# Layer 1's values and queries in another place of TensorE's order, doubled queries copied by DMA, one residual moved to VectorE

## What was changed

V1.0 and Q1x.r are projected right after K1x.0, ahead of T1.a; V1.1 and Q1x.1 right after the first scores. Q1y.r and Q1y.1 are projected no more: four DMA transfers on SyncE's queue copy them from the x queries, with the halves of the partitions exchanged. Output group 1 no longer has its residual added on TensorE: VectorE adds it from PSUM into y. Group 3's opening product goes ahead of the last mix. Banks and semaphores follow.

```diff
-    + [("Q1x.h", 1, "act"), ("Q1y.h", 4, "act"), ("K1x.0", 3, "keys"), ("T1.a", 6, "act"), ("T1.b", 5, "dve")]
-    + [("K1y.a", 2, "act"), ("K1y.b", 4, "dve"), ("Q1x.r", 7, "act"), ("Q1y.r", 6, "act"), ("V1.0", 7, "dve"), ("V1.1", 5, "dve")]
+    + [("Q1x.h", 1, "act"), ("Q1y.h", 4, "act"), ("K1x.0", 3, "keys"), ("V1.0", 0, "dve"), ("Q1x.r", 7, "keys")]
+    + [("T1.a", 6, "act"), ("T1.b", 5, "high"), ("K1y.a", 2, "act"), ("K1y.b", 4, "high"), ("V1.1", 5, "dve"), ("Q1x.1", 6, "act")]
...
# SyncE
+            for half, (name, cols) in enumerate((("Q1x.r", slice(P, HALF)), ("Q1x.1", slice(HALF, N)))):
+                sp.wait_ge(taken[FILLS[FILL_AT[name]][2]], taken_by(name))
+                for first in (0, P // 2):
+                    sp.dma_start(q1_t["y"][first:first + P // 2, cols], q1_t["x"][P // 2 - first:P - first, cols])\
+                        .then_inc(queries_moved[half], DMA)
...
# TensorE
             project("K1x.0")
+            pe.wait_ge(centred, 2)
+            project("V1.0")
+            project("Q1x.r")
             pe.wait_ge(x1_made[1], 1)
             turn_x1("a")
...
+            pe.wait_ge(taken["dve"], taken_by("V1.0"))
             score_keys(0, "x", 0, 2)
             score_keys(0, "y", 0, 2)
...
             score_keys(0, "y", 2, HT).then_inc(l1_scored, 1)
-            project("Q1x.r")
-            project("Q1y.r")
-            pe.wait_ge(taken["act"], taken_by("Q1x.r"))
-            project("V1.0")
             project("V1.1")
+            project("Q1x.1")
             for g in range(1, PAIRS):
                 pe.wait_ge(l1_masked, 2 * g)
-                if g == T:
-                    pe.wait_ge(taken["act"], taken_by("Q1y.1"))
+                if g in (2, T):
+                    pe.wait_ge(queries_moved[g // T], 2 * DMA)
                 score1(g)
-                if g in (1, 2):
-                    name = f"Q1{'xy'[g - 1]}.1"
-                    wait_bank(name)
-                    project(name)
...
-            project_later(1)
+            pe.wait_ge(l1_masked, UNITS - 1)
+            pe.wait_ge(l1_normed, 2)
+            project_out(1, 1)
             turn_inverse(3)
+            pe.wait_ge(taken["dve"], taken_by(f"W{UNITS - 2}.1"))
+            pe.wait_ge(inputs_biased, 6)
+            open_sum(1, 3)
             mix(T - 1, 0)
             mix(T - 1, 1)
-            project_later(2)
-            project_later(3)
+            open_sum(1, 2)
+            pe.wait_ge(l1_normed, 3)
+            context_terms(1, 2, ctx_t[:, 1, cols_of(GROUPS[2])], True)
+            pe.wait_ge(l1_normed, 4)
+            context_terms(1, 3, ctx_t[:, 1, cols_of(GROUPS[3])], True)
...
# VectorE
             normalise(0, 3)
+            take_v("V1.0")
             take_turned_x1("b")
             take_keys("K1y.b", k1_t["y"][:, 2 * P:HALF])
...
                 if g == 0:
-                    take_v("V1.0")
                     take_v("V1.1")
...
             copy_turned(UNITS - 1)
+            add_residual(1)
             take_stats(1, 1, 0, GROUPS[1])
...
# ScalarE
             for g in range(PAIRS + 1):
-                if g in (1, 2):
-                    w = "xy"[g - 1]
-                    take_queries(f"Q1{w}.1", q1_t[w][:, HALF:N])
...
                     exp1(2 * g)
+                    exp1(2 * g + 1)
                     if g == 0:
-                        take_queries("Q1y.r", q1_t["y"][:, P:HALF])
-                    exp1(2 * g + 1)
+                        take_queries("Q1x.1", q1_t["x"][:, HALF:N])
```

More of the change, by code:

```diff
@@ L92 @@
 TURNS, MIX1, LAST = (5, 7, 4), 6, 0
-LAST_OUT = 5
 def turned_group(g):
     return [name for u in (2 * g - 2, 2 * g - 1) for name in (f"W{u}.0", f"W{u}.1")]
-FIRST = {1: "Q1x.1", 2: "Q1y.1", 10: "R0", 12: "O1.0", 14: "R1"}
+FIRST = {10: "R0", 12: "O1.0", 14: "R1"}
 IN_TURN = [name for g in range(1, PAIRS + 1) for name in [FIRST.get(g)] + turned_group(g) if name]
@@ L106 @@
 IN_TURN.append("R3")
+LAST_OUT = TURNS[IN_TURN.index(f"W{UNITS - 2}.1") % 3]
 def taker(name):
@@ L127 @@
     + [(name, TURNS[(len(IN_TURN) - 4 + n) % 3], taker(name)) for n, name in enumerate(IN_TURN[-4:-1])]
-    + [(LAST_TURNED, LAST + 3, "dve"), ("O1.1", LAST + 1, "norm"), ("R3", TURNS[(len(IN_TURN) - 1) % 3], "act"), ("O1.2", LAST + 2, "norm"), ("O1.3", LAST_OUT, "norm")]
+    + [(LAST_TURNED, LAST + 3, "dve"), ("O1.1", LAST + 1, "dve"), ("R3", TURNS[(len(IN_TURN) - 1) % 3], "act"), ("O1.2", LAST + 2, "norm"), ("O1.3", LAST_OUT, "norm")]
 )
@@ L248, in before @@
             n = IN_TURN.index(name)
-            return IN_TURN[n - 3] if n >= 3 else ("V1.1", "V1.0", "K1y.b")[n]
+            return IN_TURN[n - 3] if n >= 3 else ("V1.1", "Q1x.r", "K1y.b")[n]
         a_loaded, b_loaded, c_loaded, x_loaded = (sem(f"{n}_loaded") for n in "abcx")
@@ L254, in build @@
         stored = sem("stored")
+        queries_moved = [sem(f"queries_moved{i}") for i in range(2)]
         zeros_made, consts_made = sem("zeros_made"), sem("consts_made")
@@ L259, in build @@
         filled = sem("filled")
-        taken = {"dve": sem("dve_took"), "act": sem("act_took"), "keys": sem("act_took_keys")}
+        taken = {"dve": sem("dve_took"), "act": sem("act_took"), "keys": sem("act_took_keys"), "high": sem("dve_took_high")}
         l0_scored, l0_clipped, l0_exped = sem("l0_scored"), sem("l0_clipped"), sem("l0_exped")
@@ L367, in project_out @@
                 name = f"O{layer}.{part}"
-                for t in range(HT):
-                    mm = pe.matmul(bank_of(name)[:, t * P:(t + 1) * P], ctx_t[:, 0, t * P:(t + 1) * P], w_t[f"O{layer}"],
-                                   start=True, stop=True)
+                for i, t in enumerate(range(*tiles_of(layer, part))):
+                    mm = pe.matmul(bank_of(name)[:, i * P:(i + 1) * P], ctx_t[:, t // HT, t % HT * P:(t % HT + 1) * P],
+                                   w_t[f"O{layer}"], start=True, stop=True)
                 mm.then_inc(filled, 1)
@@ L432, in mix @@
                         pe.wait_ge(taken["dve"], taken_by("V1.1"))
-                        pe.wait_ge(taken["act"], taken_by("Q1y.r"))
+                        pe.wait_ge(taken["act"], taken_by("Q1x.1"))
                     if qt == HT:
@@ L462, in turn_inverse @@
                 mm.then_inc(filled, 1)
[L464 to L473, removed]
             pe.wait_ge(zeros_made, 1)
@@ L550, in _ @@
             project("K1y.a")
-            pe.wait_ge(taken["dve"], taken_by("T1.b"))
+            pe.wait_ge(taken["high"], taken_by("T1.b"))
             project("K1y.b")
@@ L555, in _ @@
             pe.wait_ge(taken["act"], taken_by("K1y.a"))
+            pe.wait_ge(taken["dve"], taken_by("V1.0"))
             score_keys(0, "x", 0, 2)
             score_keys(0, "y", 0, 2)
-            pe.wait_ge(taken["dve"], taken_by("K1y.b"))
+            pe.wait_ge(taken["high"], taken_by("K1y.b"))
             score_keys(0, "x", 2, HT)
             score_keys(0, "y", 2, HT).then_inc(l1_scored, 1)
-            project("Q1x.r")
-            project("Q1y.r")
-            pe.wait_ge(taken["act"], taken_by("Q1x.r"))
-            project("V1.0")
             project("V1.1")
+            project("Q1x.1")
             for g in range(1, PAIRS):
                 pe.wait_ge(l1_masked, 2 * g)
-                if g == T:
-                    pe.wait_ge(taken["act"], taken_by("Q1y.1"))
+                if g in (2, T):
+                    pe.wait_ge(queries_moved[g // T], 2 * DMA)
                 score1(g)
-                if g in (1, 2):
-                    name = f"Q1{'xy'[g - 1]}.1"
-                    wait_bank(name)
-                    project(name)
                 if g == 10:
@@ L620, in take_turned_x1 @@
                 dve.wait_ge(filled, filled_by(name))
-                dve.tensor_copy(x_t1[:, first * P:last * P], bank_of(name)[:, 0:(last - first) * P]).then_inc(taken["dve"], 1)
+                dve.tensor_copy(x_t1[:, first * P:last * P], bank_of(name)[:, 0:(last - first) * P]).then_inc(taken["high"], 1)
             def take_keys(name, target):
@@ L626, in take_keys @@
                 dve.tensor_scalar(target, bank_of(name)[:, 0:(last - first) * P], b_col[name.split(".")[0]], None, ALU.add)\
-                   .then_inc(taken["dve"], 1)
+                   .then_inc(taken["high"], 1)
             def make_clip_mask(kt, count):
@@ L674, in scale_pair, with add_residual @@
                 dve.tensor_tensor(target, bank[:, mix_bank(p), :], norm_row[:, p % 2, :], ALU.mult).then_inc(l0_scaled, 1)
[L676 to L681, removed]
+            def add_residual(part):
+                name = f"O1.{part}"
+                tiles = slice(*GROUPS[part])
+                dve.wait_ge(filled, filled_by(name))
+                dve.wait_ge(inputs_biased, 5 + part)
+                dve.tensor_tensor(y[:, tiles, :], bank_of(name)[:, 0:(tiles.stop - tiles.start) * P].rearrange("p (t f) -> p t f", f=P),
+                                  x_bo[:, tiles, :], ALU.add).then_inc(taken["dve"], 1)
```

(9 more changed lines are left out.)

## The program it belongs to

```python
# layer 0, per head
scores = clip((q @ k.T) / sqrt(32), -10, 10)
attn = softmax(where(adj == 0, -10, scores))
out0 = layernorm(attn @ v @ Wo.T + bo + x) * gamma + beta
x = layernorm(x + out0)
# layer 1, per head
scores = where(adj == 0, -inf, (q @ k.T) / sqrt(32))
out1 = nan_to_num(softmax(scores)) @ v @ wo.T + bo
x = layernorm(x + out1)
```

## The kernel as it stood

| | |
|---|---|
| time, median of 3 runs | 154.5 us (154.33 to 172.94) |
| the profiled execution's own time | 154.31 us |
| its span on the slowest core (core 5) | 152.5 us; the 8 cores 149.8 to 152.5 us |
| TensorE busy | 143.8 us, 94% |
| VectorE busy | 126.6 us, 83% |
| ScalarE busy | 121.8 us, 80% |
| L751, masked maximum, VectorE | 32 of 1221 ns |
| L761, copy of a half unit, VectorE | 32 of 684 ns |
| L936, exponential, ScalarE | 32 of 1139 ns |
| layer 1's first scores (L403) in the chain | 2.02 us at 72.90 us |
| scores of a later pair (L403) in the chain | 1.07 us |

### Profiler output for the unedited kernel

One profiled execution on the slowest core, in us unless ns is written; L12 is line 12 of the kernel. 1 busy time (PEld: TensorE's weight loads), 2 busy tenths in 40 slices (PEclk: granted clock), 3 DMA queues, 4 the chain that ended last, 5 costly groups with the idle time before them and its releaser, 6 DMA issues.

```text
span 152.5 us, 4203 instructions; the slowest of 8 cores (149.8 to 152.5 us)
## 1 busy us (share of the span) xinstructions
PE 143.8 (94%) x1690; PEld 85.7 (56%) x1690; DVE 126.6 (83%) x239; ACT 121.8 (80%) x212; POOL 78.0 (51%) x59
## 2 busy tenths in 40 slices
PE   6999999999999899985999999999999999999990
PEld 2654222233456465753566567666676768666980
DVE  0269899999997999795478996989898989999763
ACT  3259999999989999887077998888889885888922
POOL 5530299999573694973999999910020000151100
PEclk9999999999999999999699999999999999999999
DMA  4999939189991000000000000000000000002002
GB/s 146 153 118 163 161 73 214 61 93 139 148 158 25 4 0 4 0 0 2 4 0 0 0 6 2 4 0 0 4 0 0 4 0 4 0 4 71 4 0 69
DMA packets 6787, 7.02 MB, mean 46 GB/s; under 512 B 240, under 2 KB 5360, under 8 KB 6768
## 3 DMA queue, kind: packets, MB, share of 16 engines
q0 software_dynamic: 4208, 4.19, 21.1%
q1 hardware_dynamic: 2560, 2.56, 6.3%
HBM read 10.42 MB, written 0.52 MB: 72 GB/s over the span
## 4 chain that ended last, share of the span: by engine, by line
PE 78%; ACT 8%; DVE 8%; issue 4%; DVEq 0%; ACTq 0%
PE bank L423 17%; PE bank L318 10%; PE bank L403 10%; PE bank L443 10%; PE bank L342 9%; PE bank L360 7%; PE bank L303 6%; PE bank L477 2%; ACT stage L936 2%; ACT ring L915 2%; PE bank L376 2%; PE bank L300 2%; ACT norm_row L921 2%; DVE stats L698 1%; PE bank L385 1%
## 5 line engine op out<-in xcount | busy, mean ns | idle before, releaser
L751 DVE CUSTOM_DVE_ANT_0 stage<-bank,bias_mask 128x1024 f32<-128x1024 f32 x32 | 37.9, 1221 | 7.7 <-PE bank L403 4.2
L936 ACT ACTIVATE stage<-stage,row_max 128x1024 f32<-128x1024 f32 x32 | 36.3, 1139 | 0.0
L423 PEld LDWEIGHTS bank<-ident,stage 128*128 128x128 f32 x256 | 27.7, 140 | 11.3 <-ACT stage L936 8.5
L423 PE MATMUL bank<-ident,stage 128*128 128x128 f32 x256 | 32.6, 277 | 0.9 <-ACT stage L936 0.3
L915 ACT ACTIVATE ring<-stage 128x1024 f32<-128x1024 f32 x32 | 32.2, 1044 | 0.7 <-DVE stage L657 0.7
L1076 POOL TENSOR_SCALAR bias_mask<-bias_mask 128x1024 bf16<-128x1024 bf16 x8 | 29.0, 3629 | 4.2 <-DVE x_tok L738 3.6
L946 ACT ACTIVATE ring<-bank 128x512 f32<-128x512 f32 x32 | 19.1, 596 | 8.7 <-PE bank L423 8.6
L761 DVE COPY ring<-bank 128x512 f32<-128x512 f32 x32 | 20.8, 684 | 0.3 <-PE bank L423 0.2
L1133 POOL TENSOR_TENSOR norm_row<-inv_sum,ones 128x128 f32<-128x128 f32 (+2 forms) x4 | 2.5, 613 | 35.4 <-DVE inv_sum L768 35.4
L657 DVE SCALAR_TENSOR_TENSOR stage<-bank,clip_mask 128x1024 f32<-128x1024 f32 x16 | 18.8, 1215 | 1.7 <-PE bank L318 1.3
L403 PE MATMUL bank<-k1x_t,q1x_t 32*128 32x512 f32 (+1 forms) x68 | 19.0, 643 | 0.0
(11 more groups left out here) (102 smaller groups left out, 177.7 us busy)
## 6 DMA issues: line engine op xcount, KB each, us to landing
bias_mask<-adj POOLq DMA_DIRECT2D x1, 2048.0 KB, 17.6
clip_mask<-adj_t POOLq DMA_DIRECT2D x3, 512.0 KB, 11.0
c_in<-pack_c SPq DMA_DIRECT2D x1, 704.0 KB, 7.7
x_tok<-x SPq DMA_DIRECT2D x1, 512.0 KB, 3.9
a_in<-pack_a SPq DMA_DIRECT2D x1, 387.5 KB, 3.0
b_in<-pack_b SPq DMA_DIRECT2D x1, 384.0 KB, 4.9
clip_mask<-adj_t POOLq DMA_DIRECT2D x2, 128.0 KB, 6.0
clip_mask<-adj_t POOLq DMA_DIRECT2D x1, 256.0 KB, 6.4
```

The source lines that it names most:

```text
L423: mm = pe.transpose(bank_of(name)[:, t * P:(t + 1) * P], stage[:, u % STAGE, (HT * c + t) * P:(HT * c + t + 1) * P], ident[:, :])
L751: dve.tensor_tensor_reduce(out=stage[:, u % STAGE, :], in0=bank[:, 2 * (u % 2):2 * (u % 2) + 2, :].rearrange("p h n -> p (h n)"), in1=bias ...
L936: act.activation(stage[:, u % STAGE, :], stage[:, u % STAGE, :], ACT.Exp, bias=row_max[:, u:u + 1], scale=-1.0, accum_out=row_sum[:, u:u + ...
```

## Expected

TensorE was taken as the limit most of the time, with VectorE limiting the stretch before the first context product. From 154.5 us, 2.1 for work and 1.4 for clock gave 151.0, stated as 151.2 us; range 150.2 to 153.0.

## On the chip

New time over old: 0.973, so faster.

The changed kernel took 150.22 and 150.28 us, the kernel before 154.33 and 154.5 us: ratio 0.973, 95% interval 0.9688 to 0.9772, about 4.2 us faster. Two further executions of each kernel were slow (170.6 us, with cores of one die at a mean granted clock of 0.82, against 172.9 and 174.3 us before); the forecast has no term for them, and they are left out of the ratio and of all that follows, though they lift the changed kernel's median over all four to 160.43 us.

What follows compares the result with a forecast made beforehand.

Steps and rivals of the forecast that it cites:

- 0.35 us charged for overfilling the gap: Before the second half's transposes: V1.0 (1.02 us) and Q1x.r (0.8) exceed TensorE's idle 1.46 us by about 0.35 us.
- a tail said to cancel: At the end: TensorE loses a 0.2 us opening product, VectorE gains a 0.4 us addition, partly hidden by a 0.2 us wait.
- 0.2 us kept back for a clock that might still fall: On one core the clock may still fall, so the summed 151.0 us was stated as 151.2 us.
- TensorE's queue carries every gain there through to the end: From the first context product at 90.57 us, waits are nearly all TensorE; moving that product forward moves the end.
- The work: Between 74.9 and 90.6 us: 3.7 us less TensorE work brings the first context product 2.1 us earlier.
- about 3.8 us a pair: Before the first context product: VectorE becomes the limit, with two masked maxima (1.22 us each) and two ring copies (0.68).
- one eviction of 0.67 us dropped: Before the first context product: ScalarE loses a 0.67 us eviction, dropped along with Q1y.r and Q1y.1.
- The clock: After the gap: filling it stops the fall to half clock on most cores, worth about 1.4 us on the slowest.
- The transfers had time to spare: Copied y queries: they are needed several microseconds after their transfers land.
- The way to a slower kernel: From 76 to 87 us: waiting TensorE falls to half clock, losing about 3 us; tail costs 0.4 us; 155.5 us total.

## Looking back

### Why the prediction was right in its main causes, and which of its steps failed

**Direction and causes.** The forecast was 151.2 us, 150.2 to 153.0, with faster by over 2% as the likeliest outcome. The kernel took 150.22 and 150.28 us against 154.33 and 154.5 before (ratio 0.973). The main cause is work moved or removed from between layer 1's first scores and its first context product (the first product of exponentials and values): 2.46 us. The second is TensorE's clock, 1.37 us on the slowest core. With 0.2 us from the tail and 0.07 of remainder that is the 4.1 us by which the slowest core's span shrank, 152.5 to 148.4 us. The forecast named both main causes. Three terms of its sum failed, all in the same direction, which is why the kernel came out at the fast edge of the range: 0.35 us charged for overfilling the gap (measured: nothing), a tail said to cancel (0.2 us faster), and 0.2 us kept back for a clock that might still fall (it did not).

**That TensorE's queue carries every gain there through to the end** was right. The first context product moved from 90.50 to 86.62 us after the span's start (3.88 us), and the 57 us behind it changed by the tail's 0.2 us alone.

**The work: forecast 2.1 us, measured 2.46.** The forecast followed VectorE's maxima and copies from the first scores on, with about 3.8 us a pair, and took off 0.35 us because the 1.82 us of moved projections would not fit TensorE's idle 1.46 us. That deduction was the main step that failed. It added durations of instructions that overlap on TensorE: in the gap the two projections took 1.61 us from the first's start (68.48 us) to the start of the transposes behind them (70.09 us), which used to start at 70.14 us. In both kernels these transposes waited for VectorE's normalised tokens, and in neither for the projections.

That the forecast without the deduction, 2.45 us, meets the measured 2.46 is in part luck. The early pairs did run at VectorE's pace, but at 3.64 and 3.73 us instead of 3.8: the second, third and fourth scores started at 76.24, 79.88 and 83.61 us and waited for the maxima each time. And the forecast counted ScalarE's part only as one eviction of 0.67 us dropped, while before the change ScalarE held the chain of this stretch for about 4 us, with that eviction between its exponentials.

Every core at full clock shows the same times, within 0.02 us, from the start of the transposes behind the gap (us):

| kernel | 2nd scores | 3rd | 4th | first context product |
|---|---|---|---|---|
| before | 7.04 | 11.10 | 15.34 | 18.99 |
| only values and queries moved into the gap | 6.15 | 10.21 | 14.45 | 18.10 |
| all of the change but that move | 6.97 | 10.61 | 14.35 | 17.35 |
| the changed kernel | 6.15 | 9.79 | 13.53 | 16.53 |

The move gains its 0.89 us before the second scores and nothing after. Copying the y queries instead of projecting them (with the x queries of tiles 4 to 7 projected ahead of the second scores) gains little by then and 1.64 us by the first context product. Together they gave 2.46 us, against a sum of 2.53.

**The clock: forecast 1.4 us and sure of most cores only, measured 1.37 us on the slowest core and 1.25 to 1.29 on the other three whose clock had fallen.** There the stretch from the transposes behind the gap to the first context product took 20.36 instead of 18.99 us, 1.23 us of it up to the end of the first scores. The forecast showed 0.95 us of its 1.4, in those scores, and not where the rest came from. With the gap filled by products that nobody reads and all real work in its old place, the granted clock stayed 1.00 in that stretch on all cores, all eight needed 18.99 to 19.01 us, and the kernel was 0.7% faster (ratio 0.993, 0.9905 to 0.9955), though TensorE did more. With the rest of the change but an open gap, three of eight cores fell again and the kernel took 152.47 us (ratio 0.990), so over half of the gain was lost. The 0.2 us that the forecast kept back for one core still falling were not needed: in the profiled execution, at 150.22 us, none fell, and in the one at 150.28 us no core took longer than 148.5 us. The Trainium skill, in "TensorE: Matmul & The Clock Gate", section "What's actually happening", says that the slower rate is the default and that activity releases it; the run with useless products agrees, as only activity was added there.

**The tail: forecast to cancel, measured 0.2 us faster.** The forecast charged VectorE 0.4 us for adding a residual, partly hidden, and credited TensorE 0.2 us at the end of its queue. The addition (0.41 us at 141.72 us) ran beside TensorE's last mix and delayed nothing. What the sum left out is that group 1's opening product, of two tiles (0.43 us), leaves TensorE altogether; group 3's, of one tile (0.22 us), took its place ahead of the mix. With the old tail put back alone the first to last context product took 57.31 us instead of 57.12.

**The transfers had time to spare,** as forecast. A median of 2.2 to 2.3 us passed from issue to landing; the first was issued at 72.71 us, and the scores that need the first pair started at 79.88 us after a wait for VectorE, not for a transfer. "DMA: Bandwidth & Descriptors" of the Trainium skill, section "Rules for kernel authors", advises to issue early and to wait late; these copies do that, and no wait for them shows in the trace.

**The way to a slower kernel,** a fall of the clock between 76 and 87 us where TensorE waits for VectorE, did not come. The waits ahead of the second to fourth scores were 0.57 to 0.66 us each, and the granted clock stayed 1.00 on the slowest core. Its 155.5 us does not follow from the two costs given with it either: 3 us and 0.4 us on top of 151.2 are 154.6 us.

### What to carry to other kernels

Look at the granted clock per core and per stretch, not only at the mean: a fall on the last cores alone sets the time of all eight, and an idle stretch of TensorE can cost twice, once as idle time and once more, by a fallen clock, in the work behind it. Before moving work into a gap, cut the trace at a few fixed events: here the stretches of cores at full clock agreed within 0.04 us, where the spans of the same cores lay up to 1 us apart. And when adding up what fits into a gap, go from start to start of neighbouring instructions, not by their durations, as these overlap.

### What the runs showed of the hardware that was not expected

The fall of the clock met the cores that came late. In the profiled execution of the kernel before, cores that reached the transposes behind the gap at 69.80, 69.92, 69.96 and 70.14 us after their start fell; those at 68.82, 69.02, 69.70 and (another) 69.80 us did not. With the gap emptied in the changed kernel, 69.76, 70.12 and 70.27 us fell, and five cores at up to 69.60 us did not. The 1.25 to 1.37 us thus came on top of the latest cores' delay. Arriving late is not enough: with the values and queries moved into the gap, three cores got there at 70.11 to 70.19 us and none fell. Why arrival matters was not tried. "TensorE: Matmul & The Clock Gate" of the Trainium skill, section "What's actually happening", says that the activity monitor runs freely and is not started afresh by a kernel; the same program falling on some cores only agrees with that, but no run here isolates it.

A fall at the very end cost nothing. With useless products in the gap, core 0's mean granted clock was 0.89 after the last context product, yet the stretch took 4.66 us as at 1.00: the clock fell in the last 1.9 us, when TensorE's 1.09 us of work there was done.
